# Unread products in TensorE's waiting times, another static order, and two pairs' scaling on VectorE

**Profiler page.** One profiled execution on the slowest core, in us unless ns is written; L12 is line 12 of the kernel. 1 busy time (PEld: TensorE's weight loads), 2 busy tenths in 40 slices (PEclk: granted clock), 3 DMA queues, 4 the chain that ended last, 5 costly groups with the idle time before them and its releaser, 6 DMA issues.

```text
span 777.1 us, 12486 instructions
## 1 busy us (share of the span) xinstructions
PE 639.4 (82%) x4840; PEld 384.4 (49%) x4840; DVE 478.5 (62%) x906; ACT 297.7 (38%) x404; POOL 195.5 (25%) x192
## 2 busy tenths in 40 slices
...
GB/s 190 263 216 152 111 160 147 105 140 167 72 153 149 172 207 16 176 115 145 105 180 170 159 151 99 126 208 71 154 129 148 88 113 135 71 81 45 43 27 14
DMA packets 63019, 100.48 MB, mean 129 GB/s; under 512 B 10464, under 2 KB 20704, under 8 KB 62960
## 3 DMA queue, kind: packets, MB, share of 16 engines
...
HBM read 56.02 MB, written 42.86 MB: 127 GB/s over the span
## 4 chain that ended last, share of the span: by engine, by line
PE 51%; DVE 14%; DMA 10%; POOL 9%; issue 7%; ACT 5%; SPq 3%; POOLq 0%; DVEq 0%; ACTq 0%
PE pg L619 20%; PE pf L619 9%; PE pv L619 8%; PE mxp L619 7%; DVE mx L1039 6%; PE exq L619 4%; ACT P L907 3%; DMA mden<-in_mrow 3%; POOL xnf L1178 2%; PE pa L619 2%; DMA outputs<-OG 2%; DMA QT<-orows 2%; POOL xn L1178 1%; POOL rstd L1193 1%; DMA k_rows<-ngs 1%
## 5 line engine op out<-in xcount | busy, mean ns | idle before, releaser
L1039 DVE TENSOR_REDUCE mx<-mxp 128x4 f32<-128x1024 f32 x180 | 220.2, 1223 | 118.2 <-PE mxp L619 117.5
L907 ACT ACTIVATE P<-exq 128x1024 f32<-128x1024 f32 x188 | 192.4, 1023 | 154.3 <-PE exq L619 144.9
L619 PE MATMUL mxp<-KT,QT 26*128 26x256 f32 (+1 forms) x720 | 97.8, 352 | 49.7 <-issue 25.5
L619 PEld LDWEIGHTS mxp<-KT,QT 26*128 26x128 f32 (+1 forms) x720 | 60.6, 205 | 109.3 <-issue 51.7
L619 PE MATMUL pv<-P,V 128*16 128x256 f32 (+1 forms) x1536 | 108.8, 408 | 1.0 <-ACT P L907 0.5
L619 PE MATMUL exq<-QT,KT 28*128 28x256 f32 (+1 forms) x752 | 101.7, 349 | 9.2 <-ACT P L907 8.5
L619 PEld LDWEIGHTS exq<-QT,KT 28*128 28x128 f32 (+1 forms) x752 | 61.9, 201 | 34.3 <-ACT P L907 18.8
L619 PE MATMUL pg<-V,arena 128*128 128x512 bf16 (+1 forms) x288 | 71.7, 383 | 3.7 <-DVE arena L994 1.8
L1193 POOL TENSOR_TENSOR rstd<-rstd,mhalf 128x2 f32<-128x2 f32 x32 | 24.7, 772 | 170.8 <-DVE rstd L961 170.4
L1154 DVE SCALAR_TENSOR_TENSOR arena<-arena,pg 128x256 f32<-128x256 f32 (+1 forms) x45 | 18.8, 418 | 73.1 <-ACT arena L941 72.7
L619 PE MATMUL pg<-arena,wg 128*128 128x256 f32 (+1 forms) x180 | 56.3, 440 | 8.2 <-DVE arena L1158 7.0
(11 more groups left out here) (115 smaller groups left out, 797.1 us busy)
## 6 DMA issues: line engine op xcount, KB each, us to landing
...
```

The source lines that it names most:

```text
L619: return nc.tensor.matmul(o, l, r, start=start, stop=stop, skip_group_check=True)
L907: nc.scalar.activation(P[:, u % PR:u % PR + w, :].rearrange("p u t -> p (u t)"), exp_banks(i, p, k)[:, 512 * (u % 2):512 * (u % 2) + 512 * ...
L1039: nc.vector.tensor_reduce(mx[i][:, b, :, c:c + 5:4].rearrange("p s u -> p u s"), max_banks(i, p, k)[:, :].rearrange("p (u s t) -> p u s t" ...
```

**Starting point.**

| | before |
|---|---|
| median of three executions | 782.95 us |
| the profiled execution's own time | 778.86 us |
| its span | 777.1 us |
| mean granted TensorE clock | 0.899 |
| TensorE busy / VectorE / ScalarE / GpSimd | 639.4 / 478.5 / 297.7 / 195.5 us |
| the chain of work that ended last, by engine | PE 51%, DVE 14%, DMA 10%, POOL 9%, issue 7%, ACT 5% |

**Reference program.**

```python
x = x + tanh(g_xattn[0]) * xattn0(layernorm(x), ctx, ctx)   # 16 heads, bq/bk/bv, masks
x = x + tanh(g_ffn[0])   * ffn0(layernorm(x))               # scores = x @ w_r; best half of the rows;
                                                            # gelu(x_sel @ w1 + b1) @ w2 + b2; put back, rest 0
x = x + tanh(g_xattn[1]) * xattn1(layernorm(x), ctx, ctx)   # 8 heads, no projections
x = x + tanh(g_ffn[1])   * ffn1(layernorm(x))               # weights lut[idx]; silu(gate) * up, then down
```

**Change tried.** TensorE's list gets 216 steps named `hold_...`, with 891 products in all. Each is a 128x128 float32 product of the identity with itself, put into a bank that the step's wait shows to be free; nothing reads the result. 364 of them stand behind `mlp0_added`, 211 behind `q_taken`, 128 behind a `shift_ready`, the rest behind four other waits. The order of the steps is another one on every engine, made with durations of the full clock. The scaling in stages 0, 2 and 3 is done by VectorE for pairs 0 and 7, and by GpSimd for the others as before. The diff is cut: the lists are far longer, and the waits of the other `hold_...` steps are alike.

```diff
--- before.py
+++ after.py
 ORDER = {
...
-        query0.0.0-1 key0.0.0-1 value0.0.0-1 lut.0.0-10 query0.1.0-1 lut.0.11-14 key0.1.0-1 lut.0.15 value0.1.0-1 lut.0.16-17 max0.0.0-1 lut.0.18-19
...
+        query0.0.0-1 key0.0.0-1 hold_spare.0.8 hold_spare.0.3 lut.0 value0.0.0-1 lut.0.1-5 hold_spare.0.2 lut.0.6-10 query0.1.0-1 lut.0.11 key0.1.0-1
+        lut.0.12-15 value0.1.0-1 lut.0.16-18 max0.0.0-1 lut.0.19-20 max0.0.2 hold_spare.0.3 max0.0.3 hold_spare.0.5 max0.0.4 hold_spare.0.5 max0.0.5
+        hold_spare.0.5 max0.0.6 lut.0.21 max0.0.7 hold_spare.0.5 max0.0.8 hold_spare.0.5 max0.0.9 hold_spare.0.5 max0.0.10 hold_spare.0.5 max0.0.11
+        lut.0.22 max0.0.12 lut.0.23 max0.0.13 hold_spare.0.4 max0.0.14 hold_spare.0.5 max0.0.15 lut.0.24-25 hold_spare.0.1 turnmax0.0 lut.0.26-31
...
+        exp0.2.1 hold_value1.0.8 hold_value1.0.3 exp0.2.2 up2.1.7 pv0.2 turnmax1.0 exp0.2.3-5 pv0.2.1 down2.1.0-1 exp0.2.6 query0.4.0-1 down2.1.2
+        exp0.2.7 down2.1.3-7 exp0.2.8 spread.1.0-1 pv0.2.2-3 hold_query0.4.2 exp0.2.9 hold_query0.4.8 hold_query0.4.2 exp0.2.10 hold_query0.4.8
+        exp0.2.11 hold_query0.4.8 hold_query0.4.3 exp0.2.12 pv0.2.4-5 hold_query0.4.2 exp0.2.13 hold_query0.4.8 hold_query0.4.1 exp0.2.14
+        hold_query0.4.8 hold_query0.4.3 exp0.2.15 pv0.2.6 hold_query0.4.1 pv0.2.7 exp1.0 hold_query0.4.8 hold_query0.4.3 exp1.0.1 hold_query0.4.3
+        max1.1 hold_query0.4.1 exp1.0.2 hold_query0.4.5 max1.1.1 pv1.0 exp1.0.3 max1.1.2 hold_query0.4.5 exp1.0.4 pv1.0.1 max1.1.3 exp1.0.5
+        hold_query0.4.7 max1.1.4 exp1.0.6 hold_query0.4.3 key0.4.0-1 max1.1.5 exp1.0.7 pv1.0.2 hold_mlp0.1.1 pv1.0.3 value0.4.0-1 max1.1.6
...
+        up3.5.8-9 values1.7 max1.7.6-7 hold_mlp0.7.3 up3.5.10-11 hold_mlp0.7.7 turnmax1.7 down3.5.0-11 hold_mlp0.7.8 hold_mlp0.7.1 exp1.7.0-1
+        hold_mlp0.7.6 exp1.7.2 hold_mlp0.7.4 exp1.7.3 pv1.7 exp1.7.4 hold_mlp0.7.2 pv1.7.1 turn3.6 exp1.7.5-6 up3.6.0-1 exp1.7.7 hold_mlp0.7.5
+        up3.6.2-3 pv1.7.2-3 up3.6.4-5 hold_mlp0.7.6 up3.6.6-7 hold_mlp0.7.6 up3.6.8-9 hold_mlp0.7.6 up3.6.10-11 hold_mlp0.7.6 down3.6.0-11
+        hold_mlp0.7.8 hold_mlp0.7.8 hold_mlp0.7.8 hold_mlp0.7.8 hold_mlp0.7.4 turn3.7 up3.7.0-11 hold_shift1.7.2 down3.7.0-11""",
...
+        stats0.0.0-2 scale0.0 diagonals.0.0-1 lut.0.0-2 maskrows.0 lut.0.3-4 value0b.0 stats0.1 diagonals.0.2 stats0.1.1-2 lut.0.5 diagonals.0.3-4
...
+        hidden3.6.0-7 invert1.7 hidden3.6.8-11 resid1.7 add3.6 resid1.7.1 stats3.7.0-2 scale3.7 hidden3.7.0-11 add3.7""",
...
-        stats0.0 scale0.0 splitq0.0 splitk0.0 stats0.1 scale0.1 splitq0.1 stats0.2 splitk0.1 scale0.2 splitq0.2 splitk0.2 stats1.0 stats0.3 scale0.3
...
+        stats0.0 splitq0.0 splitk0.0 stats0.1 scale0.1 stats0.2 splitq0.1 scale0.2 splitk0.1 splitq0.2 splitk0.2 stats1.0 stats0.3 scale0.3
...
+        inner2.7.0-1 stats2.7 splitq1.7 stats3.5 scale3.5 stats3.6 scale3.6 stats3.7""",
...
+                elif name == "hold_start":
+                    pe.wait_ge(weights_loaded, 16 * 7)
+                    hold(pa, k)
+                elif name == "hold_spare":
+                    pe.wait_ge(weights_loaded, 16 * 7)
+                    hold(pf, k)
...
+                elif name == "hold_mlp0":
+                    pe.wait_ge(mlp0_added, p + 1)
+                    hold(pf, k)
+                elif name == "hold_mlp1":
+                    pe.wait_ge(mlp1_added, p + 1)
+                    hold(pg, k)
+                elif name == "hold_query0":
+                    pe.wait_ge(q_taken, p + 1)
+                    hold(pa, k)
...
+            def hold(bank, n):
+
+                for _ in range(n):
+                    mm(bank[:, 0:128], ident[:, :], ident[:, :])
...
+                elif name == "scale0":
+                    if p > 0:
+                        dve.wait_ge(q_projected, 2 * p)
+                    scale(0, xin[p % 3], xn0, p)
+                elif name == "scale2":
+                    dve.wait_ge(tokens_picked, p + 1)
+                    if p > 0:
+                        dve.wait_ge(q_split[1], 2 * p)
+                    scale(2, x2[p % 3], xnm, p)
+                elif name == "scale3":
+                    if p > 0:
+                        dve.wait_ge(stored, 16 * p)
+                    else:
+                        for set_rows in rows_set[0] + rows_set[1]:
+                            dve.wait_ge(set_rows, 32)
...
```

More of the change, by code:

```diff
@@ L111 @@
     "sp": """
[L112 to L123, removed]
@@ L229 @@
[L229 to L236 removed]
+        loadc0.0 loadx.0 loadx.1 storeq0.0 storek0.0 loadx.2 loadc0.1 loadq0.0 loadk0.0 storeq0.1 weights.0 weights.1 storek0.1 loadq0.1 loadk0.1
@@ new lines @@
+        shift0.0 out0.0 weights.2 weights.3 storeq0.2 out0.0.1-2 loadc1.0 out0.0.3 gather0.0 invert0.0 loadc0.2 spread0.0 loadq0.2 loadx.3 storek0.2
+        loadk0.2 shift0.1 storek1.0 out0.1 storeq0.3 loadk1.0 storeq1.0 loadq1.0 out0.1.1-3 gather0.1 invert0.1 loadc0.3 spread0.1 loadq0.3 loadx.4
+        storek0.3 shift0.2 loadc1.1 loadk0.3 storek1.1 loadk1.1 storeq0.4 out0.2 shift1.0 out0.2.1 storeq1.1 out0.2.2 loadq1.1 out0.2.3 gather0.2
+        invert0.2 loadc0.4 spread0.2 loadq0.4 out1.0.0-1 storek0.4 shift0.3 gather1.0 loadx.5 loadk0.4 loadc1.2 invert1.0 spread1.0 shift1.1 storek1.2
@@ new lines @@
+        loadk1.2 out0.3.0-1 storeq1.2 loadq1.2 out0.3.2-3 gather0.3 storeq0.5 invert0.3 loadc0.5 spread0.3 loadq0.5 storek0.5 loadx.6 shift0.4
+        loadc1.3 loadk0.5 out1.1.0-1 gather1.1 invert1.1 add3.0 spread1.1 storek1.3 shift1.2 loadk1.3 storeq0.6 out0.4 storeq1.3 out0.4.1-2 loadq1.3
+        out0.4.3 gather0.4 loadq0.6 invert0.4 loadc0.6 spread0.4 loadx.7 storek0.6 shift0.5 loadk0.6 out1.2.0-1 loadc1.4 gather1.2 add3.1 invert1.2
+        spread1.2 shift1.3 storek1.4 loadk1.4 storeq0.7 out0.5.0-1 storeq1.4 loadq1.4 out0.5.2-3 gather0.5 loadc0.7 invert0.5 spread0.5 loadq0.7
@@ new lines @@
+        storek0.7 out1.3.0-1 shift0.6 loadk0.7 gather1.3 loadc1.5 invert1.3 spread1.3 out0.6 add3.2 storek1.5 shift1.4 loadk1.5 out0.6.1 storeq1.5
+        loadq1.5 out0.6.2-3 shift0.7 loadc1.6 gather0.6 invert0.6 spread0.6 out1.4.0-1 storek1.6 gather1.4 invert1.4 spread1.4 add3.3 loadk1.6
+        shift1.5 out0.7.0-3 gather0.7 loadc1.7 invert0.7 spread0.7 storeq1.6 loadq1.6 out1.5.0-1 gather1.5 invert1.5 spread1.5 storek1.7 shift1.6
+        add3.4 storeq1.7 loadk1.7 loadq1.7 out1.6.0-1 gather1.6 invert1.6 spread1.6 shift1.7 add3.5 out1.7.0-1 gather1.7 invert1.7 spread1.7 add3.6
@@ new lines @@
+        add3.7""",
+    "pe": """
+        query0.0.0-1 key0.0.0-1 hold_spare.0.8 hold_spare.0.3 lut.0 value0.0.0-1 lut.0.1-5 hold_spare.0.2 lut.0.6-10 query0.1.0-1 lut.0.11 key0.1.0-1
+        lut.0.12-15 value0.1.0-1 lut.0.16-18 max0.0.0-1 lut.0.19-20 max0.0.2 hold_spare.0.3 max0.0.3 hold_spare.0.5 max0.0.4 hold_spare.0.5 max0.0.5
+        hold_spare.0.5 max0.0.6 lut.0.21 max0.0.7 hold_spare.0.5 max0.0.8 hold_spare.0.5 max0.0.9 hold_spare.0.5 max0.0.10 hold_spare.0.5 max0.0.11
+        lut.0.22 max0.0.12 lut.0.23 max0.0.13 hold_spare.0.4 max0.0.14 hold_spare.0.5 max0.0.15 lut.0.24-25 hold_spare.0.1 turnmax0.0 lut.0.26-31
+        query0.2 exp0.0 lut.0.32-34 exp0.0.1 lut.0.35-37 exp0.0.2 lut.0.38-39 hold_spare.0.4 exp0.0.3 lut.0.40 pv0.0 exp0.0.4 pv0.0.1 lut.0.41
+        exp0.0.5 lut.0.42-44 exp0.0.6 lut.0.45-46 query0.2.1 exp0.0.7 lut.0.47 pv0.0.2 exp0.0.8 lut.0.48 pv0.0.3 exp0.0.9 lut.0.49-50 exp0.0.10
+        lut.0.51 pv0.0.4 exp0.0.11 lut.0.52-53 exp0.0.12 lut.0.54 pv0.0.5 exp0.0.13 lut.0.55-56 exp0.0.14 lut.0.57 pv0.0.6 exp0.0.15 lut.0.58
+        hold_spare.0.2 pv0.0.7 lut.0.59-73 key0.2.0-1 lut.0.74-76 value0.2.0-1 lut.0.77-79 turnmax0.1 lut.0.80-86 rank.0 lut.0.87-93 pick.0
+        lut.0.94-95 up2.0.0-3 exp0.1 lut.0.96-97 exp0.1.1 query0.3 up2.0.4-5 lut.0.98 exp0.1.2 up2.0.6 query0.3.1 up2.0.7 pv0.1 exp0.1.3 lut.0.99-101
+        exp0.1.4 down2.0.0-2 pv0.1.1 exp0.1.5 lut.0.102 down2.0.3-7 exp0.1.6 spread.0.0-1 pv0.1.2 exp0.1.7 lut.0.103-106 exp0.1.8 lut.0.107 pv0.1.3
+        exp0.1.9 lut.0.108-109 exp0.1.10 lut.0.110 hold_query0.3.4 exp0.1.11 lut.0.111 pv0.1.4 exp0.1.12 lut.0.112 pv0.1.5 exp0.1.13 lut.0.113-114
+        exp0.1.14 lut.0.115 pv0.1.6 exp0.1.15 lut.0.116 hold_query0.3.3 pv0.1.7 max1.0 lut.0.117-118 max1.0.1 lut.0.119-120 max1.0.2 lut.0.121-122
+        max1.0.3 lut.0.123-125 max1.0.4 lut.0.126-127 max1.0.5 hold_query0.3.1 key0.3.0-1 lut.0.128-129 value0.3 lut.0.130-131 value0.3.1 max1.0.6
+        lut.0.132-133 turnmax0.2 lut.0.134-136 values1.0 lut.0.137-138 rank.1 max1.0.7 lut.0.139-142 pick.1 lut.0.143 up2.1.0-3 exp0.2 up2.1.4-6
+        exp0.2.1 hold_value1.0.8 hold_value1.0.3 exp0.2.2 up2.1.7 pv0.2 turnmax1.0 exp0.2.3-5 pv0.2.1 down2.1.0-1 exp0.2.6 query0.4.0-1 down2.1.2
[4 more added lines that the diff above has]
+        hold_query0.4.7 max1.1.4 exp1.0.6 hold_query0.4.3 key0.4.0-1 max1.1.5 exp1.0.7 pv1.0.2 hold_mlp0.1.1 pv1.0.3 value0.4.0-1 max1.1.6
```

(69 more changed lines are left out.)

164 lines of the change are left out of this document (57 added, 107 removed).

**After the run.** Run time went up by 7.5%.

The changed kernel takes 844.59 us, the median of four executions (842.69 to 844.85), against 782.63 us before. The ratio is 1.0748, with a 95% interval of 1.0701 to 1.0795: 7.5% slower. The prediction was 750 us. Ratios are estimated from the fast executions of both kernels and need not equal the quotients of the medians beside them.

What follows compares the result with a forecast made beforehand. TensorE was taken to bound the kernel, busy 639.4 of 777.1 us. The sum: 783 - 30 (clock) + 10 (misplaced products) - 5 (moved scaling) - 8 (new order) = 750 us, 8 times in 10 between 722 and 776.

Steps and rivals of the forecast that it cites:

- The price of an unread product: On TensorE: an unread 128x128 float32 product takes 0.13 us at full clock, so 891 of them make 114 us.
- The room: In TensorE's waits: 138 us of idle time plus the freed work hold the 114 us of unread products.
- The charge of 10 us: For unread products standing where waits turn out short and delaying real work, mostly mid-run: 10 us added.
- What a full clock gives back: On TensorE: filled waits hold the clock near 0.98, sparing about 62 us of work, 51% on the chain: 30 us saved.
- The new order: Step order on the engines: it can cover the chain's 7% issue and 10% DMA, counted at 8 us saved.
- The moved scaling: Two pairs' scaling in three stages, from GpSimd to VectorE, partly on the chain: 5 us saved.
- The way to the other side: Unread products misfit the waits, a third ahead of ready work, clock's gain mostly off the chain: near 800 us; slower 0.10.

**Why the prediction was wrong.**

The mechanism was right: the clock falls in TensorE's waits, and unread products hold it up (0.982 against 0.899). The sum failed in one term above all, the price of those products, and that turned the sign. The changed kernel is slower because each unread product holds TensorE for 0.22 us and not for the 0.13 us of the forecast, about 196 us in all and not 114. That is more than the gaps take, and the rest delays work that is read: the same order without the products took 784.05 us, 60 us less.

**The price of an unread product, the step that failed.** The prediction read "x16, 2.05 us" in the timeline as sixteen products and took 0.13 us each, 114 us for 891. But a float32 product is two records in this trace: 891 products left 1,782. The same slip could have been caught before the run, since the code makes 128 products of that kind (8 pairs, 8 blocks, 2 halves) and the page of the kernel before counted 256 (behind the bar: busy us, mean ns):

```profile
L619 PE MATMUL pf<-xsT,w 128*128 128x128 f32 x256 | 44.0, 330 | 1.1 <-ACT ohT L923 0.6
```

Read as eight products, the 2.05 us are 0.26 us each. The price in a longer block is 0.22 us: 42 products took 9.38 us. For 891 that is about 196 us.

That the price is the cause was tested by halving it and leaving everything else: with each unread product made a transpose, which is one record of 0.11 us, the kernel took 772.1 us instead of 844.59 us (ratios to the kernel before 0.9807 and 1.0748, each with an interval of under 0.01 to either side). Half as many products, at the old price each, gave 775.75 us. Without any, in the same new order, it was 784.05 us. So 1,782 records cost 60 us over none, and half of them, in either form, save 8 to 12 us. The transposes are also what the forecast thought it was buying: 98 us of unread work for all 891 steps, near its 114, and 772.1 us.

**The room, and where it lay.** The prediction saw 138 us of idle time plus 62 us of freed work and found 114 us small beside it. Against 196 us there was no slack in that sum. The room itself was smaller, too: without the products, the new order left TensorE idle for 146.5 us, and the higher clock freed about 36 us (worked out below), 183 us together, less than the products took. And a fixed list needs slack at each place, not in all: with the products in, TensorE still stood idle for 46.7 us. Where the last pair's normalized rows were ready at 816.31 us, TensorE went on with 36 unread products until it took the rows at 819.80. Ahead of the router, 42 of them made ready data wait 5.3 us. With transposes in their place the same two spots fit, or nearly: TensorE took the last rows 0.05 us after they came, and the block of 42 took 4.58 us and kept the router's data waiting for 0.4 us. The charge of 10 us for misplaced products was the same error again, since it was made for products at 0.13 us; in its place stands the loss of 60 us, with the clock's gain already in it.

**What a full clock gives back.** The prediction took 62 us of work from the clock, 51% of it on the chain, so 30 us. With 891 transposes the clock was 0.968. TensorE's busy time without them was about 607 us (an estimate: 705.5 - 891 times 0.11), against 636.4 us in the same order with none: 29 us less. The time fell by 12 us (784.05 to 772.1), by the ratios 2.0% or 15 us. So about half of what TensorE saves reaches the end, as the share of the chain had it; the saving itself was set about twice too high. Little of that is the clock's fault, though with the transposes only two thirds of what was missing came back (0.898 to 0.968): in the changed kernel, at 0.982, the same reckoning (795.9 - 1,782 times 0.11, against 636.4) gives 36 us, an estimate, and not 62 either. So the sum of busy time times missing clock is itself too large; why isn't shown.

**The new order.** The prediction counted 8 us for it, and no run bears that out. Without unread products the new order with the moved scaling took 784.05 us (ratio 1.0002), and the old order with the moved scaling 778.44 us (0.9899, interval 0.9811 to 0.9986). At the low clock (0.898 and 0.896) the new order gains nothing. What it is worth against the old one at a held clock wasn't tried.

**The moved scaling.** The prediction's 5 us agree with the run of it alone, 778.44 us, but that run can't tell 1 us from 15 (ratio 0.9811 to 0.9986), and the reading behind the term was loose. Of the two pieces of GpSimd scaling that were quoted from the chain, 4.21 us at 20.59 us belongs to the second pair (pair 1) and 2.44 us at 713.47 us to the seventh (pair 6), and both of these stay on GpSimd. The piece that was moved stands at the end of the run. In the kernel before, the last pair's scaling lay in the chain that ended last and took GpSimd 2.42 us:

```profile
749.50 2.42 POOL L1178 TENSOR_SCALAR xnf<-x,mv,rstd 128x256 f32<-128x256 f32 x2 [0.18 <-POOL rstd L1193]
```

VectorE takes 0.74 us for it now. That is 1.7 us of the 5; where the rest of the gain came from isn't shown, so that the size of this term may be luck.

**The way to the other side** that the prediction named was products that don't fit the waits, a third of them ahead of ready work, with the clock's gain mostly off the chain, near 800 us. Unread products did stand ahead of ready work, by 3.5 and 5.3 us in the two blocks. How many of them did wasn't counted. In these two blocks the price alone was the reason, since transposes in the same places fit, or nearly. The way was given too small a chance, and a size that came from the wrong price.
